# Slots and gaps kept in SBUF, gathers two batches ahead, slots computed in the turn of the choice, four neighbouring tokens to a partition in attention and the last stage

**Profiler page.** One profiled execution on the slowest core, in us unless ns is written; L12 is line 12 of the kernel. 1 busy time (PEld: TensorE's weight loads), 2 busy tenths in 40 slices (PEclk: granted clock), 3 DMA queues, 4 the chain that ended last, 5 costly groups with the idle time before them and its releaser, 6 DMA issues. The chain is left out here.

```text
span 1850.5 us, 38452 instructions
## 1 busy us (share of the span) xinstructions
PE 1595.5 (86%) x10427; PEld 1296.5 (70%) x10427; DVE 1446.1 (78%) x3335; ACT 1274.2 (69%) x2426; POOL 893.5 (48%) x652
## 2 busy tenths in 40 slices
PE   5754299999999993765399999999999999699998
PEld 3332299999999993655367777777777777478887
DVE  3785588888888883665399999999999999556665
ACT  2586266666666661444299999999999999454553
POOL 2357300000000003555389899988998899323443
PEclk9786699999999996777699999999999999899999
DMA  3545667666766753778699899988898888302210
GB/s 62 210 158 179 236 199 232 222 208 226 231 210 218 231 185 93 241 236 241 185 295 272 262 270 261 271 254 270 257 270 270 261 261 262 79 8 61 68 34 35
DMA packets 290434, 371.37 MB, mean 201 GB/s; under 512 B 66774, under 2 KB 176279, under 8 KB 289879
## 3 DMA queue, kind: packets, MB, share of 16 engines
q1 hardware_dynamic: 283990, 353.95, 63.2%
q0 software_dynamic: 6400, 16.92, 2.7%
HBM read 301.76 MB, written 69.03 MB: 200 GB/s over the span
## 5 line engine op out<-in xcount | busy, mean ns | idle before, releaser
L1892 ACT ACTIVATE att_probs<-att_negated,att_neg_max 128x512 f32<-128x512 f32 x512 | 373.1, 729 | 23.0 <-DVE att_neg_max L1939 23.0
L1948 DVE TENSOR_TENSOR att_pT_lo<-att_pT_bank,att_pT_hi 128x512 fp32r<-128x512 f32 x512 | 351.2, 686 | 0.4 <-ACT att_pT_hi L1900 0.3
L1436 POOL DMA_INDIRECT qkv_e_row<-scratch_e_rows,qkv_slots x64 | 63.7, 995 | 547.1 <-DMA qkv_slots<-scratch_slots 530.4
L1846 PE MATMUL att_pT_bank<-kept_ident,att_probs 128*128 128x128 f32 x2048 | 308.0, 273 | 0.0
L1900 ACT CAST att_pT_hi<-att_pT_bank 128x512 fp32r<-128x512 f32 x512 | 296.0, 578 | 5.8 <-PE att_pT_bank L1846 0.2
L1846 PEld LDWEIGHTS att_pT_bank<-kept_ident,att_probs 128*128 128x128 f32 x2048 | 256.4, 141 | 43.8 <-issue 0.9
L1837 PE MATMUL att_score_bank<-att_qk 128*128 128x512 f32 x512 | 241.8, 473 | 23.1 <-DMA att_qk<-scratch_qk_rows 20.9
L1858 PE MATMUL att_mix_bank<-att_pT_hi,att_v 128*33 128x512 f32 x512 | 222.3, 434 | 1.1 <-ACT att_mixed L1906 1.1
L1858 PE MATMUL att_mix_bank<-att_pT_lo,att_v 128*33 128x512 f32 x512 | 202.0, 395 | 0.0
L1217 PE MATMUL moe_down_bank<-moe_w_hi,moe_hid_hi 128*128 128x256 f32 x624 | 182.4, 292 | 12.9 <-DVE moe_hid_lo L1282 12.8
L1939 DVE CUSTOM_DVE_ANT_0 att_negated<-att_score_bank,attention_ahead_bias 128x512 f32<-128x512 f32 x256 | 175.2, 685 | 6.3 <-PE att_score_bank L1837 1.8
(11 more groups left out here) (352 smaller groups left out, 4136.1 us busy)
## 6 DMA issues: line engine op xcount, KB each, us to landing
attention_ahead_bias<-in_fside_Bx16xSxS_dram SPq DMA_DIRECT2D x64, 1024.0 KB, 6.1
att_bias<-in_fside_Bx16xSxS_dram SPq DMA_DIRECT2D x64, 1024.0 KB, 6.2
moe_w<-in_L_cond_exp_w_dram SPq DMA_DIRECT2D x58, 1024.0 KB, 7.2
att_qk<-scratch_qk_rows SPq DMA_DIRECT2D x384, 64.0 KB, 5.3
moe_ahead_w<-in_L_cond_exp_w_dram SPq DMA_DIRECT2D x20, 1024.0 KB, 5.4
scratch_e_rows<-moe_out SPq DMA_DIRECT2D x39, 256.0 KB, 2.0
scratch_v_rows<-qkv_v_parts SPq DMA_DIRECT2D x8, 1056.0 KB, 9.1
att_v<-scratch_v_rows SPq DMA_DIRECT2D x128, 66.0 KB, 4.9
```

The costliest lines, as they stand in the source:

```text
L1436: eng.indirect_dma_start(e_row[h][j][:, t, :], None, k["e_rows"], bass.IndirectOffsetOnAxis(slots[h][:, 2 * t + j:2 * t + j + 1], 0)).then ...
L1846: last = eng.transpose(pT_bank[s % 4][:, c * P:(c + 1) * P], probs[s % 4][:, c * P:(c + 1) * P], k["ident"][:])
L1892: eng.activation(probs[s % 4][:], negated[s % 4][:], ACT.Exp, bias=neg_max[s % 4][:], scale=-1.0).then_inc(probs_ready, 1)
L1948: eng.tensor_tensor(pT_lo[j % 2][:, :, cols], pT_bank[s % 4][:].rearrange("p (c q) -> p c q", q=P), pT_hi[j][:, :, cols].bitcast(F32), ALU ...
```

**Starting point.**

| what | value |
| --- | --- |
| time, median of three runs | 1854.62 us (1853.95 to 1857.43) |
| the profiled execution's own time | 1852.22 us |
| its span | 1850.5 us |
| TensorE busy | 1595.5 us (86%) |
| VectorE busy | 1446.1 us (78%) |
| ScalarE busy | 1274.2 us (69%) |
| GpSimd busy | 893.5 us (48%) |
| DMA packets, data, mean rate | 290434, 371.37 MB, 201 GB/s |
| packets under 512 B, under 2 KB | 66774, 176279 |
| q/k/v stage, 760 to 900 us: TensorE, VectorE, GpSimd busy | 92.23, 82.08, 77.18 us |
| granted TensorE clock there; share of DMA time | 0.78; 0.77 |

**Reference program.**

```python
# x: (8, 512, 256) float32
hidden = gelu(x @ down_W.T + down_b)                       # per batch an expert of 16
x = layernorm((expert(hidden) + domain_emb) @ up_W.T + up_b + x) * gamma + beta
h = layernorm(x); h = (h - mean_over_tokens) * rsqrt(var_over_tokens + 1e-8)
h = h * style_gamma + style_beta
gates, idx = top_k(softmax(h @ router_w), 2); gates = gates / gates.sum(-1)
x = x + sum_over_the_2_experts(gate * (relu(h @ w1[e] + b1[e]) @ w2[e] + b2[e]))
xm = layernorm(x) * (1 + scale) + shift                    # from the timestep
q, k, v = heads(xm @ Wq + bq), heads(xm @ Wk + bk), heads(xm @ Wv + bv)   # 16 heads of 16
p = softmax(where(mask, -inf, q @ k.T / 4 + attention_bias))  # bias (8, 16, 512, 512)
x = xm + (p @ v) @ Wo + bo
x = x + gelu_sigmoid((layernorm(x) * g2 + beta2) @ W1 + b1) @ W2 + b2
out = rotate_groups_of_4_features(x, theta, phi)
```

**Patch.** The row numbers and the gaps stay in SBUF, in tiles that live through the kernel (`row_i`, `gap`); their stores and loads are gone. `stage_qkv` gathers batch b + 2 in the body of batch b as before, but waits only until batch b is mixed. The gates of all batches are computed once. In routing, `count` and `assign` of a pair stand behind its own `choose`; the scatter of the pair before is spread in five parts over GpSimd's body. In attention and the last stage token `4 * p + t` lies in partition `p`: the loads of bias, mask, heads and x3 and the stores of heads and output go by that order, and ScalarE writes q permuted.

```diff
@@ -538,8 +534,8 @@
                     eng.dma_start(x_in[h][:], by_token(w["x"][ds(2 * i + h, 1)])).then_inc(x_loaded[h], 16)
                 def load_mask(i):
-                    eng.dma_start(mask_raw[:].bitcast(I32), w["mask_Bx1xSxS_bk0"][ds(2 * i, 2)]
-                                  .rearrange("b o (t p) s -> p (b o t) s", p=P)).then_inc(mask_loaded, 16)
+                    eng.dma_start(mask_raw[:].bitcast(I32).rearrange("p (b t) s -> p b (t s)", b=2), w["mask_Bx1xSxS_bk0"][ds(2 * i, 2)]
+                                  .rearrange("b o (p t) s -> p b (o t s)", p=P)).then_inc(mask_loaded, 16)
                 def store_y0(i, h):
                     eng.wait_ge(y0_ready, 2 * i + h + 1)
...
@@ -550,11 +546,6 @@
                     eng.wait_ge(x_used, 2 * i + h - 1)
                     eng.sem_inc(passed_sp, 1)
                     load_x(i, h)
-
-                def store_gaps(i):
-                    eng.wait_ge(slots_ready, i + 1)
-                    eng.sem_inc(passed_sp, 1)
-                    eng.dma_start(k["gaps"][ds(i, 1)].rearrange("o p n -> (o p) n"), gap[:]).then_inc(gaps_stored, 16)
                 def store_mask(i, next):
...
@@ -569,7 +560,6 @@
                             next_x(i + 2, h)
                     if before:
                         store_mask(i - 1, True)
-                        store_gaps(i - 1)
                     if next:
                         for h in two:
...
@@ -695,8 +680,6 @@
                 def body(i, next, after, before=True):
                     if next:
                         up(i + 1, 1)
-                    if before:
-                        count(i - 1)
                     if after:
                         for h in two:
                             turn_x(i + 2, h, free=(zT_sb, 2 * i + h + 1))
@@ -709,6 +692,7 @@
                         logits(i, h)
                     if after:
                         up(i + 2, 0)
+                    count(i)
                     if next:
                         for h in two:
                             turn_z(i + 1, h, free=(rows_sb, 2 * i + h + 1))
...
@@ -868,16 +851,22 @@
                                                    h_rows[:, (2 * i + t // TT) % (B // 2), t % TT, :], None).then_inc(scattered[i], 16)
                 def body(step, i, next, before=True):
+                    part = iter(zip((0, 1, 2, 4, 5), (1, 2, 4, 5, T2)))
+
+                    def some():
+                        if before:
+                            scatter(i - 1, range(*part.__next__()))
+
                     for h in two:
+                        some()
                         if next:
                             root(step, 0, 2 * i + 2 + h, h)
                         time_root(2 * i + h, h)
-                    scattered_by = (0, 3, 5, T2)
-                    for n in range(3):
-                        if before:
-                            scatter(i - 1, range(scattered_by[n], scattered_by[n + 1]))
-                        if next and n < 2:
-                            root(step, 1, 2 * i + 2 + n, n)
+                    for h in two:
+                        some()
+                        if next:
+                            root(step, 1, 2 * i + 2 + h, h)
+                    some()
                 step = Chain(eng, pool)
...
@@ -961,8 +950,7 @@
                 def assign(step, i):
-                    eng.wait_ge(gaps_stored, 16 * (i + 1))
-                    eng.tensor_tensor(gap[:], top[:, 1, :], top[:, 0, :], ALU.subtract)
+                    eng.tensor_tensor(k["gap"][:, ds(i, 1), :].rearrange("p o t -> p (o t)"), top[:, 1, :], top[:, 0, :], ALU.subtract)
                     eng.wait_ge(rank_ps, i + 1)
                     eng.sem_inc(passed_dve, 1)
...
@@ -982,21 +970,19 @@
                         if next:
                             add_residual(step, i + 1, h)
                         time_moments(step, i, h)
-                    if before:
-                        assign(step, i - 1)
                     for h in two:
                         style(step, i, h)
                     if next:
                         for h in two:
                             first_affine(step, i + 1, h)
                     choose(step, i)
+                    assign(step, i)
                 eng.memset(zeros[:], 0.0).then_inc(zeroed, 1)
                 for h in two:
...
@@ -1010,7 +996,6 @@
                     assert step.n == per_pair, step.n
                 step = Chain(eng, dve, ahead_of_loop + (PAIRS - 2) * per_pair)
                 body(step, PAIRS - 1, False)
-                assign(step, PAIRS - 1)
...
@@ -1056,7 +1041,7 @@
                 step(eng.tensor_tensor(over[:], over[:], shift[:].unsqueeze(1).to_broadcast(wide), ALU.mult))
                 step(eng.tensor_reduce(row_of[:], over[:], AX_X, ALU.add))
                 step(eng.tensor_tensor(row_of[:], row_of[:], slot, ALU.add))
-                eng.tensor_copy(row_i[:].rearrange("p i n -> p (i n)"), row_of[:]).then_inc(rows_known, 1)
+                eng.tensor_copy(k["row_i"][:], row_of[:])
                 for n, (tile, (name, _, _)) in enumerate(zip(whole, SPLIT_WEIGHTS)):
...
@@ -1299,7 +1284,7 @@
 def head_bias(w, head):
-    return w["fside_Bx16xSxS_0"].rearrange("b h (t p) s -> (b h) p t s", p=P)[ds(head, 1)].rearrange("o p t s -> (o p) t s")
+    return w["fside_Bx16xSxS_0"].rearrange("b h (p t) s -> (b h) p t s", p=P)[ds(head, 1)].rearrange("o p t s -> (o p) t s")
...
@@ -1374,16 +1355,12 @@
             @block.sync
             def _(eng):
                 def load(i, h):
-                    own = lambda table, width: table[ds(i, 1), :, h * width:(h + 1) * width].rearrange("o p n -> (o p) n")
-                    eng.dma_start(slots[h][:], own(k["slots"], 2 * TT)).then_inc(slots_loaded[h], 16)
-                    eng.dma_start(gap[h][:], own(k["gaps"], TT)).then_inc(x_loaded[h], 16)
                     eng.dma_start(x[h][:], k["y0"][ds(2 * i + h, 1)].rearrange("o (t p) d -> p (o t) d", p=P)
                                   ).then_inc(x_loaded[h], 16)
                 def load_after(b, i, h):
                     eng.wait_ge(z_ready, b + 1)
-                    eng.wait_ge(e_gathered[h], 16 * 2 * TT * (i + 1))
                     eng.sem_inc(passed_sp, 1)
                     load(i + 1, h)
...
@@ -1427,28 +1404,28 @@
             @block.gpsimd
             def _(eng):
-                def gather(i, h, tiles):
-                    if tiles.start == 0:
-                        eng.wait_ge(slots_loaded[h], 16 * (i + 1))
-                        eng.sem_inc(passed_pool, 1)
+                def gather(b, tiles):
+
+                    if tiles.start == 0 and b >= 2:
+                        eng.wait_ge(summed, b - 1)
                     for t in tiles:
                         for j in two:
-                            eng.indirect_dma_start(e_row[h][j][:, t, :], None, k["e_rows"],
-                                                   bass.IndirectOffsetOnAxis(slots[h][:, 2 * t + j:2 * t + j + 1], 0)
-                                                   ).then_inc(e_gathered[h], 16)
+                            at = (b * TT + t) * 2 + j
+                            eng.indirect_dma_start(e_row[b % 2][j][:, t, :], None, k["e_rows"],
+                                                   bass.IndirectOffsetOnAxis(k["row_i"][:, at:at + 1], 0)
+                                                   ).then_inc(e_gathered[b % 2], 16)
                 def root(b):
                     eng.wait_ge(var_ready, b + 1)
                     eng.tensor_tensor(rstd[:], var[:], k["half"][:, 0:TT], ALU.pow).then_inc(rstd_ready, 1)
-                def body(b, i, h, next, after):
-
+                def body(b, h, next, after):
                     if after:
-                        gather(i + 1, h, range(0, TT // 2))
+                        gather(b + 2, range(0, TT // 2))
                     if next:
                         root(b + 1)
                     if after:
-                        gather(i + 1, h, range(TT // 2, TT))
+                        gather(b + 2, range(TT // 2, TT))
                     eng.wait_ge(v_high, b + 1)
...
@@ -1457,9 +1434,10 @@
                                       ).then_inc(x3_ready, 1)
                 for h in two:
-                    gather(0, h, range(TT))
+                    gather(h, range(TT))
                 root(0)
-                each_batch(eng, body)
+                for b in range(B):
+                    body(b, b % 2, b + 1 < B, b + 2 < B)
             @block.tensor
...
@@ -1516,23 +1494,22 @@
                                                   bias=col(k["ada_shift"]))
                         last.then_inc(xT_sb, 1)
-                def gate_odds(b, i, h):
-                    eng.wait_ge(x_loaded[h], 32 * (i + 1))
-                    eng.activation(odds[h][:], gap[h][:], ACT.Exp).then_inc(odds_ready, 1)
-
                 def body(b, i, h, next, after):
                     eng.wait_ge(qk_split, 4 * (b + 1))
```

(58 more changed lines are left out.)

**After the run.** New time over old: 0.9919, so faster.

The kernel after takes 1839.7 us, the median of twelve runs (1832.75 to 1848.15); the kernel before took 1855.55 us beside it (twelve runs, 1850.64 to 1859.1). The ratio is 0.9919, 95% interval 0.9898 to 0.994: 0.8% or about 16 us faster. The forecast was 1829 us, with a range of 1815 to 1844.

A forecast was written before the change was run, and what follows sets the result against it. The prediction saw slack in GpSimd's slot-load wait in q/k/v and late scatters in routing, with attention's engines nearly always busy. Gains of 18 + 2 + 5 - 1 + 1 + 0.5 = 25.5 us gave 1829 us, range 1815 to 1844.

The forecast's parts named there:

- 18 us from five batches, and 2 us at the start: q/k/v stage: without GpSimd's wait for slots, 3.4 to 3.6 us saved in each of five batches; first gathers 2 us.
- 5 us in routing, 1 us for its price, 1 us for the missing stores: Routing: earlier slots and scatters gain 5 us; VectorE's waits and delayed roots cost 1; dropped slot and gap stores gain 1.
- The layout brings next to nothing: Attention: engines busy 658 to 665 of 690 us, so fewer, longer packets bring next to nothing; last store perhaps 0.5 us.
- The q writes at the old length: q/k/v stage: ScalarE's permuted q writes were taken to last as long as before, with no cost in the sum.
- The rival named in the forecast: q/k/v: q writes twice as long, on the path, 22 us; routing: roots behind scatters, 8 us; 1859 us; chance of slower 0.04.

**Why the prediction was right, and where it was too large.**

The forecast was 25.5 us of gain, and 1829 us; the kernel took 1839.7, 16 us less than before (ratio 0.9919, 0.9898 to 0.994). Direction and range (1815 to 1844) held; the sum was too large by 9.7 us. The profiled execution of each kernel, 12.7 us apart, puts this down to three misses, all to the same side: the q/k/v stage and its start brought 15.2 us instead of 20, 4.6 us were lost behind that stage where the forecast had no term, and routing brought 0.4 us instead of 5 net. Attention and the last stage brought 1.7 instead of 0.5. That the time still lay in the range is owed to the range's width, not to the sum.

**The main cause.** In the stage that makes q, k and v, GpSimd no longer waits for a small load of row numbers before it gathers the expert rows of a batch. It starts the first gathers right behind its own last addition (0.16 us instead of 4.05), so the rstd of the next batch (the reciprocal square root for its layernorm), which stands behind those gathers on GpSimd, starts within 0.4 us of its variance in the middle of the stage, where it started 2.7 to 4.6 us after it. From one rstd to the next it is 19.9 us in the middle of the stage (785.93 to 845.73 in three steps), where it was 22.3 (794.23 to 861.24). The load itself is 4 KB, but SyncE issued it behind the batch's eight stores of q and k: one issued at 803.66 us held GpSimd until 811.71. Two runs show what the wait is worth: with the row numbers in SBUF and the new gathers alone the kernel took 1845.86 us against 1855.18 (ratio 0.9935, 0.9914 to 0.9957); and with an otherwise useless 4 KB load put back for GpSimd to wait for, the whole change took 1848.16 us, ratio 0.996 (0.9949 to 0.9972), an interval clear of that of the whole change. So the wait is worth about 8 us of the 16.

The rstd lines that these distances are taken from, first before, then after, and the load on SyncE before:

```profile
794.23 1.05 POOL L1442 TENSOR_TENSOR qkv_rstd<-qkv_var,kept_half 128x4 f32<-128x4 f32 x1
...
861.24 1.05 POOL L1442 TENSOR_TENSOR qkv_rstd<-qkv_var,kept_half 128x4 f32<-128x4 f32 x1
```

```profile
785.93 1.45 POOL L1420 TENSOR_TENSOR qkv_rstd<-qkv_var,kept_half 128x4 f32<-128x4 f32 x1 [0.59 <-DVE qkv_var L1558]
...
845.73 1.44 POOL L1420 TENSOR_TENSOR qkv_rstd<-qkv_var,kept_half 128x4 f32<-128x4 f32 x1 [0.59 <-DVE qkv_var L1558]
```

```profile
803.66 0.80 SPq L1378 DMA_DIRECT2D qkv_slots<-scratch_slots  x1
```

**"18 us from five batches, and 2 us at the start."** The forecast took it that rstd comes 3.4 to 3.6 us late in five batches, that this lateness goes, and that the rest of the loop, from one rstd to the end of the next variance, stays at about 19 us. The first half was right: the lateness of the rstds after the first, added up, fell from 18.2 to 0.9 us, 17.3 us less. The second half was not: the rest of the loop took 18.7 to 18.9 us in the last five batches before and 19.5 to 19.9 after, and over the stage it grew by 4.7 us. Half of that, 2.3 us, is rstd and the time from it to the next mixing; rstd itself mostly takes 1.44 us instead of 1.05. The other 2.4 us are the mixing: its first half now runs more often beside GpSimd's addition to x3, and for the seven batches it took 20.8 us where it took 18.6. In the batch at 798.96 it takes 2.85 us where the same four operations take 1.67 undisturbed; before, at 829.30, it took 1.90, though 2.75 at 806.38. In all, the stretch from the first gather to the last addition of v shrank by 13.7 us (189.4 to 175.7) and the start came 1.5 us sooner, 15.2 us where 20 were forecast. The Trainium skill, page "SBUF — State Buffer", section "SBUF: two separate sides", says that VectorE and GpSimd share one pair of ports as an exclusive lock, held for a whole instruction, and that a VectorE operation with two SBUF inputs takes part in it. The trace agrees: 2.85 us beside the GpSimd addition (797.94 to 800.34), 1.67 us without.

**The step that failed: that what this stage saves reaches the end.** The forecast had no term between the end of that stage's work and the start of attention. The stage's stores (q and k, `v_rows`, and x3, the rows that attention's result is added to) go out through SyncE's queue and have to land before attention loads them. From the start of the last addition of v on GpSimd (`v_parts`) to attention's first scores it took 20.9 us before and 25.4 after: 4.6 us given back. The other kernels agree, by one profiled execution each: without the wait it was 28.1 us (routing in its old order), 27.7 (q written in its own order) and 34.0 (row numbers in SBUF and new gathers alone, its slowest run); with the wait it was 21.1 us (the useless load put back) and 22.1 (the new layout alone). The two timelines of SyncE below, before and after, show the last two batches. The issues of a batch's ten stores follow each other all the time after the change: a batch takes 17.5 us of issuing (868.38 to 885.89), and the last `v_rows` store is issued 8.3 us after its data are complete (886.73 + 2.21 to 897.22), where it was 3.8 us before (902.35 + 2.21 to 908.37). From that issue to attention's first load it is 11.8 us in both (908.37 to 920.20, 897.22 to 909.05), so nearly all of the 4.6 us is the lateness of this issue, behind the eight stores of q and k.

```profile
892.11 0.71 SPq L1404 DMA_DIRECT2D scratch_v_rows<-qkv_v_parts  x1
894.46 2.75 SPq L1408 DMA_DIRECT2D scratch_x<-qkv_x  x1
899.03 0.61 SPq L1398 DMA_DIRECT2D scratch_qk_rows<-qkv_qk_hi  x1
...
908.37 1.03 SPq L1404 DMA_DIRECT2D scratch_v_rows<-qkv_v_parts  x1
909.51 4.59 SPq L1408 DMA_DIRECT2D scratch_x<-qkv_x  x1
920.20 1.28 SPq L1711 DMA_DIRECT2D att_qk<-scratch_qk_rows  x3
```

```profile
879.28 1.27 SPq L1381 DMA_DIRECT2D scratch_v_rows<-qkv_v_parts  x1
880.67 5.12 SPq L1385 DMA_DIRECT2D scratch_x<-qkv_x  x1
885.89 0.96 SPq L1375 DMA_DIRECT2D scratch_qk_rows<-qkv_qk_hi  x1
...
897.22 1.20 SPq L1381 DMA_DIRECT2D scratch_v_rows<-qkv_v_parts  x1
898.54 4.39 SPq L1385 DMA_DIRECT2D scratch_x<-qkv_x  x1
909.05 1.29 SPq L1691 DMA_DIRECT2D att_qk<-scratch_qk_rows  x3
```

What limits the stores was not settled. With the x3 stores issued by ScalarE's queue the q and k stores of the last batch began in time, but issuing them took 12.6 us where it took 9.3 before and 11.3 after; 25.2 us passed, as with the whole change, and the kernel took 1839.07 us. So it is not the x3 issue on SyncE alone. The DMA engines had a busy share of only 0.69 at 206 GB/s in the last 29 us of the stage after (880 to 909), 0.71 at 215 GB/s in the last 25 us before, so the profile doesn't show them full either.

**"5 us in routing, 1 us for its price, 1 us for the missing stores."** The pair of profiles shows 0.4 us. The step had the scatters of the last pair wait for the end of the earlier ones, which is so, but took it that the earlier ones would end some 5 us sooner. In both kernels 38 scatters of 1.26 us each stand behind the last second-level rstd on GpSimd (the one for the second layernorm), and GpSimd works through them one after the other; so routing ends by when that rstd comes, 153.60 us before and 152.56 after, and not by when the slots are ready. VectorE waited 0.52 and 0.57 us for TensorE's count in the first and last pair, close to the 0.7 taken. The profiled execution of the whole change was also an unusual one here: VectorE's first round, from choice to choice, took 32.6 us (92.28 to 124.88) where three other kernels with the new order took 30.1 to 30.4. With the old order put back into the changed kernel it took 1840.46 us, which these runs can't tell from the 1839.7. Over four profiles with each order the experts begin at 212.1 us on average with the new order and at 215.2 with the old one, so a gain of some 3 us is likely and not proved; the rstd named above stands at 151.5 us on average with the new order and at 154.4 with the old. The missing store of slots was worth nothing there: the experts' first TensorE instruction came 5.6 us after the load of the first rows was issued, in both kernels (208.20 to 213.80, 207.83 to 213.43).

**"The layout brings next to nothing."** Right: alone it took 1854.32 us, ratio 0.9996 (0.9983 to 1.0009), though 290434 packets became 216497. Attention and the last stage together gained 1.7 us in the pair of profiles.

**"The q writes at the old length."** Wrong, and without effect that shows: a strided write took 1.16 to 1.19 us instead of 0.69, 2.0 us of ScalarE a batch. With q written without the stride the kernel took 1838.37 us, ratio 0.9904 (0.9884 to 0.9923), inside the interval of the whole change. The rival named in the forecast was thus half there: the write did take 1.7 times as long, but not on the path. The Trainium skill, page "SBUF — State Buffer", section "Door 1: The DMA port swizzle", says that consecutive accesses within the same 16 bytes of SBUF run at full rate and that each step to another 16 bytes pays a penalty. The trace agrees: with neighbouring elements 512 bytes apart the write took 1.7 times as long.

What stays open besides: by the times the wait, with its part at the start of the stage, accounts for about 8 us of the 16 (7.6 by the ratios, 8.5 by the medians), routing perhaps for 3 and attention for 1 to 2; 2 to 4 us are not assigned. The gates computed once, the missing load of gaps and the layout on top of the slots were not timed by themselves.

**What to carry to other kernels.**

A load of a few kilobytes that an engine waits for holds up everything queued behind it on that engine, and it can be slow for its size when it is issued behind large stores (8 us from its issue to the first gather, above): here 4 us of wait in front of four gathers made rstd, which did not need the load, some 3.6 us late, and without it a batch took 2.4 us less. Before such a gain is added up, look at what follows the stage: here stores that just kept pace with the old work fell behind the faster work, and the stage's end was theirs. Moving work forward on an in-order queue helps only if what stands last in it has fewer instructions behind it; count them in both kernels.

**What the runs showed of the hardware.**

- A ScalarE activation of 128 x 512 from PSUM took 681 to 690 ns when it wrote SBUF in order and 1164 to 1186 ns when neighbouring elements went 512 bytes apart.
- Four mixing operations of VectorE (128 x 256, two SBUF inputs) took 1.67 us alone, 2.85 us when they started beside a GpSimd addition, and 5.87 us when a whole pair of such GpSimd operations (2.46 and 2.60 us) ran beside them, at 756 us after the change.
- A 4 KB load on SyncE's queue that GpSimd waited for (the useless one of the changed kernel) was issued at 733.49 us with no store ahead of it and released GpSimd at 736.72, 3.2 us later; the one issued right behind eight stores of 256 KB at 778.65 released it at 785.82, 7.2 us later.
- The spread of the times does not sort the kernels: without the wait it was 15.4 us (the whole change, 12 runs), 15.9 (the slots alone, 4 runs) and 7.0 to 13.2 in the other three; with it 5.5 (the load put back, 10 runs), 8.5 (the kernel before, 12 runs) and 12.0 (the layout alone, 10 runs). Nor is it shown that the time from the last addition of v to attention's first scores, 25 to 34 us in the former and 21 to 22 in the latter, has a part in it.
- The issue of one x3 store on SyncE (512 KB) behind the `v_rows` store took 2.8 to 4.6 us in the kernel before and 4.4 to 8.5 us in the whole change, and 0.38 to 0.43 us on ScalarE's queue.
